# Macaron block: scores of query tiles 1 and 2 back to back, values beside the next pair's scores, both high parts on ScalarE

## The chip, the cores and the metric

One core of a Trainium2 chip. The metric is the device time of one execution in microseconds. TensorE (PE) multiplies and transposes, VectorE (DVE), ScalarE (ACT) and GpSimd (POOL) work elementwise, SyncE (SP) issues transfers. Each engine runs its own list of instructions in order, and semaphores tie the lists together.

## The reference

`x` holds 16 sequences of 512 tokens with 128 features. The reference computes

```
x = x + 0.5 * ffn(layernorm(x))
x = x + attn(layernorm(x))
x = x + 0.5 * ffn(layernorm(x))
```

`ffn` sends each token to the best of 8 experts (128 to 512 to 128, each with room for 1280 tokens). `attn` normalizes again, projects down to 64 for queries and 64 for keys and values, projects up to 16 heads of 64, rotates queries and keys by position, and returns `softmax(q k^T / 8) v` through an output projection, added to its input. All in float32.

## The kernel before

It has three stages: first experts, attention, second experts. The change lies in attention, which is 128 steps: `STEPS = BATCH * PAIRS`, for each of 16 sequences 8 head pairs, so step n has pair c = n % 8 of batch b = n // 8. Each engine has a function `pair(n)` that lists what it does in step n. There is no planner: the order within each `pair`, and the semaphores, set everything.

One step for one head pair (two heads, h = 0 and 1), on 512 queries in four tiles of 128, v = 0 to 3:

- **Preparing the next pair, n + 1.** TensorE `up` (L890) makes its query (z = 0) and key (z = 1) in PSUM bank 7. ScalarE `raw` (L646) copies each to `rope_t`. SyncE swaps odd and even rows by DMA. GpSimd `rotate` multiplies by cosine (L491), the swapped copy by sine (L496), adds (L500): `qk`. Then `high` rounds `qk` to the matmul type (`qh`): z = 0 on VectorE (L1264), z = 1 on ScalarE (L653). GpSimd `low` (L505) makes the rest, `ql = qk - qh`, first z = 0, then z = 1. The first `scores` of the next step wait for both.
- **Scores.** `scores(n, par, v)` (L902) adds three products, high by high, high by low and low by high, each for two heads. Tiles 0 and 2 use PSUM banks 0 and 1, tiles 1 and 3 use banks 2 and 3.
- **Softmax.** VectorE `maxima` (L1256) takes the negative maxima of both heads; ScalarE `exps` (L660) makes exponentials and their sums, one instruction for each head with a read of the accumulator.
- **Turning.** TensorE `turn` (L915) transposes the 128x512 exponentials of both heads in eight pieces into banks 4 and 5. ScalarE `evac` (L668) copies head 0 out to `pT`, VectorE `evac` (L1270) head 1. The next `turn` waits for both. `turn` of tile 3 runs in the next step.
- **Values.** `values(n, half)` (L930) multiplies by the values for half the queries: half 0 when tiles 0 and 1 are evicted, half 1 in the next step.
- **Closing the pair before, n - 1.** VectorE `recip` (L1276, L1282) inverts the sums, TensorE `spread` (L943) transposes them into bank 7, ScalarE `spread_out` (L676) copies that, VectorE `values_out` (L1292) scales the values, TensorE `project` (L951) multiplies by the output weights into bank 7, VectorE `add_out` (L1296) adds to `x`.

Bank 7 (`M_BANK`) is shared by `up`, `spread`, `project` and small extra products. Between them stand the extras: in step c of a batch, parts of the next batch's normalization and projections (`prep`: `l_add`, `l_sums`, `l_norm_again` and `l_norm` with four activations each, `l_plus`, `l_out`, ...) and of the previous batch's routing for the second experts (`route`: `later_rows` with four activations, `places`, `firsts`, `weights`, `counted`, ...).

TensorE's order in a step before: scores 0, up 0, turn 3 of n - 1, up 1, scores 1, values of n - 1 (half 1), turn 0, spread, scores 2, turn 1, project, scores 3, values of n (half 0), extras, turn 2.

Of the kernel before, what the change touches and what calls it, by code (L numbers as in the profile page):

```python
# [30 lines left out]
GT = SEQ // P  # L31
# [3 lines left out]
STEPS = BATCH * PAIRS  # L35
# [15 lines left out]
def macaron_kernel(nc, x_d, wd_d, wqk_d, wv_d, wo_d, lns_d, lnb_d, gw_d, gb_d, w1_d, b1_d, w2_d, b2_d,  # L51
# [5 lines left out]
    with ctx:  # L57
# [3 lines left out]
        def sem(name):  # L61
            return ctx.enter_context(nc.semaphore(name))
# [62 lines left out]
        qk = sb("qk", [P, 2, SEQ])  # L125
# [109 lines left out]
        a_cos = sem("a_cos")  # L235
        a_sin = sem("a_sin")
        a_sum = sem("a_sum")
        a_high = [sem("a_high0"), sem("a_high1")]
        a_low = sem("a_low")
        a_s = sem("a_s")  # L240
        a_max = sem("a_max")
# [156 lines left out]
        def _(pool):  # L398
# [83 lines left out]
            def rotate(n, par):  # L482

                g = nc.gpsimd

                def cos(z):
                    pool.wait_ge(a_raw, n * 2 + (z + 1))
                    if n >= 1:

                        pool.wait_ge(a_low, n * 2 + z - 1)  # L490
                    g.tensor_tensor(qk[:, z, :], rope_t[:, z, :], rope[:, 2 * z, :], ALU.mult).then_inc(a_cos, 1)  # L491

                def add(z):

                    pool.wait_ge(a_swap[z], n * 32 + 32)
                    g.tensor_tensor(rope_t[:, 2 + z, :], rope_t[:, 2 + z, :], rope[:, 2 * z + 1, :],  # L496
                                    ALU.mult).then_inc(a_sin, 1)
                    pool.wait_ge(a_cos, n * 2 + (z + 1))
                    pool.wait_ge(a_sin, n * 2 + (z + 1))
                    g.tensor_tensor(qk[:, z, :], qk[:, z, :], rope_t[:, 2 + z, :], ALU.add).then_inc(a_sum, 1)  # L500

                def low(z):

                    pool.wait_ge(a_high[z], n + 1)
                    g.tensor_tensor(ql[:, par, z, :], qk[:, z, :], qh[:, par, z, :].bitcast(F32), ALU.subtract  # L505
                                    ).then_inc(a_low, 1)

                cos(0)
                cos(1)
                add(0)  # L510
                add(1)
                low(0)
                low(1)

# [50 lines left out]
        def _(act):  # L565
# [79 lines left out]
                act.wait_ge(a_up, n * 2 + (z + 1))  # L645
                act.copy(rope_t[:, z, :], ps[:, M_BANK, :]).then_inc(a_raw, 1)  # L646

            def high(n):

                if n >= 2:  # L650
                    act.wait_ge(a_s, n * 4 - 4)
                act.wait_ge(a_sum, n * 2 + 2)
                act.copy(qh[:, n % 2, 1, :], qk[:, 1, :]).then_inc(a_high[1], 1)  # L653

            def exps(n, par, v):

# [7 lines left out]
            def evac(n, par, v):  # L664

                act.wait_ge(a_pv, n * 2 + 2)
                act.wait_ge(a_t, n * 8 + (2 * v + 5))
                act.copy(pT[:, par, 0, :, v * P:(v + 1) * P],  # L668
                         ps[:, T_BANK, :].rearrange("p (c q) -> p c q", c=GT)).then_inc(a_pTa, 1)

            def spread_out(n):

                if n >= 1:
                    act.wait_ge(a_o, n)
                act.wait_ge(a_bc, n + 1)
                act.copy(bcs[:, :], ps[:, M_BANK, :]).then_inc(a_bcs, 1)  # L676

            def pair(n):

                par, c, b = n % 2, n % PAIRS, n // PAIRS  # L680
                prep, route = b < BATCH - 1, b > 0

                if n + 1 < STEPS:
                    raw(n + 1, 0)
                if n >= 1:
                    evac(n - 1, 1 - par, GT - 1)
                exps(n, par, 0)
                if n + 1 < STEPS:
                    raw(n + 1, 1)

                exps(n, par, 1)
                evac(n, par, 0)
                if n >= 1:
                    spread_out(n - 1)
                if c == 2 and route:
                    later_rows(b - 1)
                if c == 3 and prep:
                    l_norm_again(b + 1)
                    l_norm(b + 1)
                if c == 5 and route:  # L700
                    exps_of_logits(ffn[1], b - 1)

                evac(n, par, 1)
                exps(n, par, 2)

                if n + 1 < STEPS:
                    high(n + 1)
                exps(n, par, 3)
                evac(n, par, 2)
                if c == 2 and route:  # L710
                    later_rows_T(b - 1)
                if c == 3 and route:
                    x_rows(b - 1)
                if c == 4 and prep:
                    l_hT_out(b + 1)
                if c == 6 and prep:
                    l_out_v(b + 1)

            f = ffn[0]

# [30 lines left out]
            l_out_v(0, S_BANK + 3)  # L751
            for z in range(2):
                raw(0, z)
            high(0)
            for n in range(STEPS):
                pair(n)
            evac(STEPS - 1, 1, GT - 1)
# [11 lines left out]
        def _(pe):  # L769
# [124 lines left out]
            def scores(n, par, v):  # L894
                if v == 0:

                    pe.wait_ge(a_low, n * 2 + 2)

                for k, (left, right) in enumerate(((qh, qh), (qh, ql), (ql, qh))):
                    for h in range(2):  # L900
                        r = h * DH
                        last = pe.matmul(ps[:, S_BANK + v % 2 * 2 + h, :], left[r:r + DH, par, 0, v * P:(v + 1) * P],  # L902
                                         right[r:r + DH, par, 1, :], start=(k == 0), stop=(k == 2))
                last.then_inc(a_s, 1)
# [67 lines left out]
            def pair(n):  # L972

                c, b = n % PAIRS, n // PAIRS
                prep, route = b < BATCH - 1, b > 0
                f = ffn[1]

                scores(n, n % 2, 0)
                if n >= 1:
                    freed(n - 1)  # L980
                if n + 1 < STEPS:
                    up(n + 1, 0)
                if n >= 1:
                    turn(n - 1, GT - 1)
                if n + 1 < STEPS:
                    up(n + 1, 1)

                scores(n, n % 2, 1)
                if n >= 1:
                    values(n - 1, 1)  # L990
                turn(n, 0)
                if n >= 1:
                    spread(n - 1, n + 1 < STEPS)

                scores(n, n % 2, 2)
                turn(n, 1)
                if n >= 1:
                    project(n - 1)

                scores(n, n % 2, 3)  # L1000
                values(n, 0)
                if n >= 1:
                    pe.wait_ge(a_add, n + 2)
                if c == 2 and route:
                    rows_T(f, b - 1, (b - 1) % 2 * 2, M_BANK)
                if c == 3 and route:
                    gate(f, b - 1, 0, M_BANK)
                if c == 4 and prep:
                    l_turn(b + 1, M_BANK)
                if c == 5 and prep:  # L1010
                    l_down(b + 1, M_BANK)
                if c == 6 and prep:
                    l_down_v(b + 1, M_BANK)
                if c == 7 and route:
                    count(f, b - 1, M_BANK)
                turn(n, 2)

            pe.wait_ge(s_early, 16 * N_EARLY)
            f = ffn[0]
# [52 lines left out]
        def _(dve):  # L1072
# [183 lines left out]
                nc.vector.tensor_reduce(negmax[:, v % 2, :], ps[:, S_BANK + v % 2 * 2:S_BANK + v % 2 * 2 + 2, :], AX,  # L1256
                                        ALU.max, negate=True).then_inc(a_max, 1)

            def high(n):

                if n >= 2:
                    dve.wait_ge(a_s, n * 4 - 4)
                dve.wait_ge(a_sum, n * 2 + 1)
                nc.vector.tensor_copy(qh[:, n % 2, 0, :], qk[:, 0, :]).then_inc(a_high[0], 1)  # L1264

            def evac(n, par, v):

                dve.wait_ge(a_pv, n * 2 + 2)
# [29 lines left out]
            def pair(n):  # L1298
# [6 lines left out]
                if n >= 1:  # L1305
                    evac(n - 1, 1 - par, GT - 1)
                    recip(n - 1, 1 - par)

                maxima(n, 1)
                if c == 0 and b > 1:  # L1310
                    places(f, b - 2)
                if c == 1 and route:
                    spreads(0, f.stat, b - 1, f.var)
                if c == 2 and prep:
                    l_sums(b + 1)
                if c == 4 and prep:
                    l_plus(b + 1)
                if c == 5 and route:
                    firsts(f, b - 1)
                if c == 6 and route:  # L1320
                    dve.wait_ge(f.row, b)
                    weights(f, b - 1, (b - 1) % 2 * 2)
                evac(n, par, 0)
                if n >= 1:
                    values_out(n - 1, 1 - par)

                maxima(n, 2)
                evac(n, par, 1)
                if n >= 1:
                    add_out(n - 1, (n - 1) // PAIRS)  # L1330
                if n + 1 < STEPS:
                    high(n + 1)

                maxima(n, 3)
                if c == 0 and route:
                    dve.wait_ge(a_add, n + 2)
                    sums(lambda j: xt(b - 1, j), 0, f.stat)
# [5 lines left out]
                    tops(f, b - 1)  # L1343
                if c == 5 and route:
                    hots(f, b - 1)
                evac(n, par, 2)
                if c == 3 and route:
                    logits(f, b - 1, M_BANK)
                if c == 5 and prep:
                    l_out(b + 1)  # L1350
                if c == 7 and route:
                    counted(f, b - 1, M_BANK)

            f = ffn[0]
            V.memset(carry[:, :], 0.0)
# [27 lines left out]
            l_out(0, S_BANK + 2)  # L1383
            l_plus(0)
            dve.sem_inc(a_add, 2)
            high(0)
            for n in range(STEPS):
                pair(n)
            recip(STEPS - 1, 1)
# [70 lines left out]
```

## Time and profile before

| | |
|---|---|
| runs | median 2444.3 us, 2442.73 to 2444.97 |
| profiled execution, its own time | 2444.12 us |
| its span, first to last instruction | 2442.3 us |
| mean granted TensorE clock | 0.98 |
| first scores of step 0, of step 127 | 328.69 us, 2216.13 us |

The span is a little shorter than the time of the same execution, which includes what lies around the instructions. The attention stage takes the stretch between the two last numbers, and a step some 15 us. Engine busy times are in the rows further down.

### The profile page before, as it was taken

The numbers are of one execution on the slowest core, as the hardware profiler recorded it, in microseconds if no ns is written. First come the engines' busy times: TensorE is split into PE (matmuls) and PEld (weight loads), VectorE is DVE, ScalarE is ACT, GpSimd is POOL, SyncE is SP. The second block draws the span as 40 slices with busy tenths as digits, with TensorE's granted clock in tenths as the row PEclk, the third lists the DMA queues.
The fourth block names the chain that finished last, engine by engine and source line by source line (L and its number), as shares of the span: only waits on it lengthen the run. The fifth ranks groups of instructions, "written<-read, shape, count | busy, mean of one in ns | idle before, by whom it ended". The sixth has DMA issues, their size and how long they took to land.

```text
span 2442.3 us, 45830 instructions
## 1 busy us (share of the span) xinstructions
PE 2218.8 (91%) x16032; PEld 1559.9 (64%) x16032; DVE 1651.6 (68%) x3188; ACT 1502.2 (62%) x3593; POOL 1720.0 (70%) x1702
## 2 busy tenths in 40 slices
PE   4499669999999999999999999999999999996896
PEld 4367446666666666666666666666666666664675
DVE  7434347777777777777777777777777777774343
ACT  4222247777777777776767676767676767674221
POOL 5735457777777878787877787878787878774344
PEclk9999879999999999999999999999999999998898
DMA  8254211111211111212121212121212121210431
GB/s 260 99 186 159 75 57 41 56 52 45 62 44 61 51 59 49 61 44 62 44 62 44 62 49 65 45 66 40 66 40 66 42 66 46 61 44 33 145 124 63
DMA packets 99379, 170.73 MB, mean 70 GB/s; under 512 B 17360, under 2 KB 35152, under 8 KB 98832
## 3 DMA queue, kind: packets, MB, share of 16 engines
q1 hardware_dynamic: 88912, 144.59, 18.5%
q0 software_dynamic: 10240, 23.22, 2.7%
q8 instruction: 130, 2.13, 0.4%
q14 instruction: 97, 0.79, 0.1%
HBM read 36.38 MB, written 47.48 MB: 34 GB/s over the span
## 4 chain that ended last, share of the span: by engine, by line
PE 68%; DVE 11%; POOL 6%; ACT 5%; issue 4%; DMA 1%; DVEq 0%; SPq 0%; ACTq 0%; POOLq 0%
PE ps L930 15%; PE ps L915 15%; PE ps L902 12%; PE ps L890 7%; PE ps L821 6%; PE ps L834 6%; POOL ql L505 4%; DVE arena L1270 3%; PE ps L943 2%; PE ps L951 2%; DVE negmax L1256 2%; DVE oT L1292 2%; DVE x L1296 2%; DVE qh L1264 1%; ACT bcs L676 1%
## 5 line engine op out<-in xcount | busy, mean ns | idle before, releaser
L660 ACT ACTIVATE probs<-ps,negmax 128x512 f32<-128x512 f32 x1024 | 696.2, 687 | 241.8 <-DVE negmax L1256 241.6
L1256 DVE TENSOR_REDUCE negmax<-ps 128x2 f32<-128x1024 f32 x512 | 624.0, 1219 | 49.1 <-PE ps L902 43.5
L1270 DVE COPY arena<-ps 128x512 f32<-128x512 f32 x512 | 352.8, 689 | 370.3 <-PE ps L915 370.2
L491 POOL TENSOR_TENSOR qk<-rope_t,rope 128x512 f32<-128x512 f32 x256 | 326.8, 1279 | 323.1 <-ACT rope_t L646 284.7
L915 PE MATMUL ps<-ident,probs 128*128 128x128 f32 x4096 | 549.3, 277 | 1.7 <-DVE carry L1146 1.1
L915 PEld LDWEIGHTS ps<-ident,probs 128*128 128x128 f32 x4096 | 453.8, 141 | 138.1 <-issue 118.6
L930 PE MATMUL ps<-arena,ckv 128*64 128x256 f32 x4096 | 498.6, 386 | 9.8 <-ACT arena L668 8.7
L930 PEld LDWEIGHTS ps<-arena,ckv 128*64 128x64 f32 x4096 | 271.9, 136 | 214.7 <-issue 88.0
L505 POOL TENSOR_TENSOR ql<-qk,qh 128x512 fp32r<-128x512 f32 x256 | 327.4, 1300 | 46.5 <-DVE qh L1264 46.5
L668 ACT COPY arena<-ps 128x512 f32<-128x512 f32 x512 | 299.5, 585 | 95.7 <-PE ps L915 95.1
L500 POOL TENSOR_TENSOR qk<-qk,rope_t 128x512 f32<-128x512 f32 x256 | 329.1, 1286 | 36.7
L496 POOL TENSOR_TENSOR rope_t<-rope_t,rope 128x512 f32<-128x512 f32 x256 | 333.0, 1301 | 1.3 <-DMA rope_t<-rope_t 1.1
L902 PE MATMUL ps<-qh 64*128 64x512 f32 x1024 | 256.2, 497 | 33.6 <-POOL ql L505 32.4
L646 ACT COPY rope_t<-ps 128x512 f32<-128x512 f32 x256 | 152.2, 595 | 183.9 <-PE ps L890 183.9
L890 PE MATMUL ps<-stack,wr 128*128 128x512 f32 x512 | 189.2, 451 | 34.0 <-DVE parts L1251 19.1
L660 ACT ACTIVATION_READ_ACCUMULATOR probs<-ps,negmax 128x1 f32 x1024 | 205.5, 201 | 0.0
L902 PE MATMUL ps<-ql,qh 64*128 64x512 f32 x1024 | 203.1, 393 | 0.0
L902 PE MATMUL ps<-qh,ql 64*128 64x512 f32 x1024 | 202.7, 392 | 0.0
L902 PEld LDWEIGHTS ps<-qh 64*128 64x128 f32 x1024 | 95.7, 183 | 143.9 <-issue 75.6
L821 PE MATMUL ps<-xT,w1s 128*128 128x512 f32 (+1 forms) x384 | 151.3, 538 | 12.3 <-ACT xT L632 12.3
L476 POOL DMA_INDIRECT out<-arena,oidx x80 | 77.3, 967 | 97.4 <-DVE arena L1211 75.4
L476 POOL DMA_INDIRECT expert_rows<-arena,oidx x80 | 76.8, 960 | 95.2 <-DVE arena L1214 48.9
(136 smaller groups left out, 2796.3 us busy)
## 6 DMA issues: line engine op xcount, KB each, us to landing
rope_t<-rope_t SPq DMA_DIRECT2D x512, 128.0 KB, 2.1
stack<-parts SPq DMA_DIRECT2D x64, 256.0 KB, 4.3
slot_rows<-zeros SPq DMA_DIRECT2D x8, 1290.0 KB, 8.4
arena<-slot_rows SPq DMA_DIRECT2D x16, 516.0 KB, 5.5
slot_rows<-zeros SPq DMA_DIRECT2D x1, 5200.0 KB, 22.1
arena<-slot_rows SPq DMA_DIRECT2D x16, 260.0 KB, 3.5
expert_rows<-zeros SPq DMA_DIRECT2D x16, 256.0 KB
w1s<-in_w SPq DMA_DIRECT2D x16, 256.0 KB, 4.3
```

What stands on the lines that cost most here:

```text
L491: g.tensor_tensor(qk[:, z, :], rope_t[:, z, :], rope[:, 2 * z, :], ALU.mult).then_inc(a_cos, 1)
L496: g.tensor_tensor(rope_t[:, 2 + z, :], rope_t[:, 2 + z, :], rope[:, 2 * z + 1, :], ALU.mult).then_inc(a_sin, 1)
L500: g.tensor_tensor(qk[:, z, :], qk[:, z, :], rope_t[:, 2 + z, :], ALU.add).then_inc(a_sum, 1)
L505: g.tensor_tensor(ql[:, par, z, :], qk[:, z, :], qh[:, par, z, :].bitcast(F32), ALU.subtract).then_inc(a_low, 1)
L660: act.activation(probs[:, v % 2 * 2 + h, :], ps[:, S_BANK + v % 2 * 2 + h, :], ACT.Exp, bias=negmax[:, v % 2, h:h + 1], accum_out=den[:, p ...
L668: act.copy(pT[:, par, 0, :, v * P:(v + 1) * P], ps[:, T_BANK, :].rearrange("p (c q) -> p c q", c=GT)).then_inc(a_pTa, 1)
L890: last = pe.matmul(ps[:, M_BANK, :], wr[:, z, c, :], stack[:, z, t, :], start=(t == 0), stop=(t == 1))
L902: last = pe.matmul(ps[:, S_BANK + v % 2 * 2 + h, :], left[r:r + DH, par, 0, v * P:(v + 1) * P], right[r:r + DH, par, 1, :], start=(k == 0) ...
L915: last = pe.transpose(ps[:, T_BANK + h, c * P:(c + 1) * P], probs[:, v % 2 * 2 + h, c * P:(c + 1) * P], ident[:, :])
L930: last = pe.matmul(ps[h * LAT:(h + 1) * LAT, O_BANK, q], ckv[:, b % 2, t, :], pT[:, par, h, t, q], start=(t == 0), stop=(t == GT - 1))
L1256: nc.vector.tensor_reduce(negmax[:, v % 2, :], ps[:, S_BANK + v % 2 * 2:S_BANK + v % 2 * 2 + 2, :], AX, ALU.max, negate=True).then_inc(a_m ...
L1270: nc.vector.tensor_copy(pT[:, par, 1, :, v * P:(v + 1) * P], ps[:, T_BANK + 1, :].rearrange("p (c q) -> p c q", c=GT)).then_inc(a_pTb, 1)
```

## The change

On TensorE, scores 2 move up behind scores 1 and get a wait of their own for the exponentials of tile 0, whose banks they overwrite. `spread` comes next, then turn 0, and only then the values of the pair before. The values of this pair's first half move behind turn 2, to the end of the step, next to the scores of the next. Order after: scores 0, up 0, turn 3 of n - 1, up 1, scores 1, scores 2, spread, turn 0, values of n - 1, turn 1, project, scores 3, extras, turn 2, values of n.

ScalarE writes both high parts; `high` leaves VectorE, and one semaphore takes the place of two. ScalarE's eviction of tile 3 of the pair before moves behind exponentials 0 and the second raw copy, `spread_out` moves ahead of exponentials 1, `l_norm` moves from c = 3 to c = 4, and the last eviction goes behind the extras. On VectorE, maxima 2 move up behind maxima 1; extras that stood between maxima 1 and eviction 0 now stand behind `values_out`; `l_plus` moves from c = 4 to c = 5 behind maxima 3, `weights` also behind maxima 3; the extras that stood behind maxima 3 in c = 0 to 5 come ahead of it; the last eviction is last.

```diff
                 def low(z):
-                    pool.wait_ge(a_high[z], n + 1)
+                    pool.wait_ge(a_high, n * 2 + (z + 1))
...
# ScalarE
-            def high(n):
+            def high(n, z):
                 if n >= 2:
                     act.wait_ge(a_s, n * 4 - 4)
-                act.wait_ge(a_sum, n * 2 + 2)
-                act.copy(qh[:, n % 2, 1, :], qk[:, 1, :]).then_inc(a_high[1], 1)
+                act.wait_ge(a_sum, n * 2 + (z + 1))
+                act.copy(qh[:, n % 2, z, :], qk[:, z, :]).then_inc(a_high, 1)
...
-                if n >= 1:
-                    evac(n - 1, 1 - par, GT - 1)
                 exps(n, par, 0)
                 if n + 1 < STEPS:
                     raw(n + 1, 1)
+                if n >= 1:
+                    evac(n - 1, 1 - par, GT - 1)
+                    spread_out(n - 1)
                 exps(n, par, 1)
                 evac(n, par, 0)
-                if n >= 1:
-                    spread_out(n - 1)
...
                 if c == 3 and prep:
                     l_norm_again(b + 1)
+                if c == 4 and prep:
                     l_norm(b + 1)
...
                 if n + 1 < STEPS:
-                    high(n + 1)
+                    for z in range(2):
+                        high(n + 1, z)
                 exps(n, par, 3)
-                evac(n, par, 2)
...
+                evac(n, par, 2)
# TensorE
+                if v == 2:
+                    pe.wait_ge(a_exp, n * 8 + 2)
...
                 scores(n, n % 2, 1)
+                scores(n, n % 2, 2)
+                if n >= 1:
+                    spread(n - 1, n + 1 < STEPS)
+                turn(n, 0)
                 if n >= 1:
                     values(n - 1, 1)
-                turn(n, 0)
-                if n >= 1:
-                    spread(n - 1, n + 1 < STEPS)
-                scores(n, n % 2, 2)
                 turn(n, 1)
...
                 scores(n, n % 2, 3)
-                values(n, 0)
...
                 turn(n, 2)
+                values(n, 0)
# VectorE
                 maxima(n, 1)
+                maxima(n, 2)
+                evac(n, par, 0)
+                if n >= 1:
+                    values_out(n - 1, 1 - par)
                 if c == 0 and b > 1:
                     places(f, b - 2)
...
-                if c == 4 and prep:
-                    l_plus(b + 1)
                 if c == 5 and route:
                     firsts(f, b - 1)
-                if c == 6 and route:
-                    dve.wait_ge(f.row, b)
-                    weights(f, b - 1, (b - 1) % 2 * 2)
-                evac(n, par, 0)
-                if n >= 1:
-                    values_out(n - 1, 1 - par)
-                maxima(n, 2)
                 evac(n, par, 1)
                 if n >= 1:
                     add_out(n - 1, (n - 1) // PAIRS)
-                if n + 1 < STEPS:
-                    high(n + 1)
-                maxima(n, 3)
...
-                evac(n, par, 2)
+                maxima(n, 3)
+                if c == 5 and prep:
+                    l_plus(b + 1)
+                if c == 6 and route:
+                    dve.wait_ge(f.row, b)
+                    weights(f, b - 1, (b - 1) % 2 * 2)
...
+                evac(n, par, 2)
```

## Rows read from the trace of the kernel before

**Rows 1.** The page's first part: busy us, share of the span, instructions.
```profile
PE 2218.8 (91%) x16032; PEld 1559.9 (64%) x16032; DVE 1651.6 (68%) x3188; ACT 1502.2 (62%) x3593; POOL 1720.0 (70%) x1702
```
**Rows 2.** The waits, 343 to 2216 us: waiter, releaser, total us, times, longest.
```profile
PEld ps L902 <- POOL ql L505: 42.1, 82, 1.2
```
**Rows 3.** Timeline of PE: first scores of steps 56 to 64; start, us, instruction.
```profile
1162.31 0.50 PE L902 MATMUL ps<-qh 64*128 64x512 f32 x2
...
1176.70 0.50 PE L902 MATMUL ps<-qh 64*128 64x512 f32 x2 [0.27 <-POOL ql L505]
...
1191.36 0.50 PE L902 MATMUL ps<-qh 64*128 64x512 f32 x2 [0.73 <-POOL ql L505]
...
1205.65 0.50 PE L902 MATMUL ps<-qh 64*128 64x512 f32 x2
...
1235.88 0.50 PE L902 MATMUL ps<-qh 64*128 64x512 f32 x2 [0.28 <-POOL ql L505]
...
1251.00 0.50 PE L902 MATMUL ps<-qh 64*128 64x512 f32 x2
...
1267.10 0.50 PE L902 MATMUL ps<-qh 64*128 64x512 f32 x2
...
1281.30 0.50 PE L902 MATMUL ps<-qh 64*128 64x512 f32 x2
```
**Rows 4.** Timeline of PE inside step 63 (c = 7).
```profile
1270.12 0.50 PE L902 MATMUL ps<-qh 64*128 64x512 f32 x2
...
1270.69 0.39 PE L902 MATMUL ps<-qh,ql 64*128 64x512 f32 x2
1271.02 1.95 PE L930 MATMUL ps<-arena,ckv 128*64 128x256 f32 x16
1272.89 1.09 PE L915 MATMUL ps<-ident,probs 128*128 128x128 f32 x8
1273.83 0.60 PE L943 MATMUL ps<-ident,rdx 128*128 128x128 f32 x4
...
1275.25 1.09 PE L915 MATMUL ps<-ident,probs 128*128 128x128 f32 x8
```
**Rows 5.** Timeline of ACT in the same step.
```profile
1268.82 0.59 ACT L646 COPY rope_t<-ps 128x512 f32<-128x512 f32 x1 [1.13 <-PE ps L890]
...
1269.78 0.70 ACT L660 ACTIVATE probs<-ps,negmax 128x512 f32<-128x512 f32 x1
...
1271.03 0.22 ACT L660 ACTIVATION_READ_ACCUMULATOR probs<-ps,negmax 128x1 f32 x1
1271.12 0.60 ACT L646 COPY rope_t<-ps 128x512 f32<-128x512 f32 x1
...
1275.99 0.59 ACT L668 COPY arena<-ps 128x512 f32<-128x512 f32 x1 [0.89 <-PE ps L915]
...
1278.47 0.62 ACT L653 CAST qh<-qk 128x512 fp32r<-128x512 f32 x1
```
**Rows 6.** Timeline of DVE in the same step.
```profile
1268.11 1.23 DVE L1256 TENSOR_REDUCE negmax<-ps 128x2 f32<-128x1024 f32 x1
...
1278.13 0.54 DVE L1264 CAST qh<-qk 128x512 fp32r<-128x512 f32 x1
```
**Rows 7.** Timeline of POOL in the same step.
```profile
1271.80 1.27 POOL L491 TENSOR_TENSOR qk<-rope_t,rope 128x512 f32<-128x512 f32 x1 [0.97 <-ACT rope_t L646]
...
1278.75 2.50 POOL L505 TENSOR_TENSOR ql<-qk,qh 128x512 fp32r<-128x512 f32 x2 [0.36 <-DVE qh L1264]
```
**Rows 8.** Timeline of PE at the start of step 62 (c = 6).
```profile
1253.24 0.73 PE L890 MATMUL ps<-stack,wr 128*128 128x512 f32 x2 [1.28 <-DVE parts L1251]
```
**Rows 9.** Timeline of PE in step 59 (c = 3).
```profile
1217.32 0.44 PE L930 MATMUL ps<-arena,ckv 128*64 128x256 f32 x2 [0.58 <-ACT arena L668]
```
**Rows 10.** Timeline of ACT in step 59.
```profile
1213.61 1.65 ACT L604 ACTIVATE xh<-x,shift,rst 128x128 f32<-128x128 f32 x4
```
**Rows 11.** Timeline of DVE in step 64 (c = 0).
```profile
1287.52 1.18 DVE L1151 TENSOR_SCALAR route<-route 128x4 f32<-128x4 f32 x1
```

More of the change, by code:

```diff
@@ L237, in macaron_kernel @@
         a_sum = sem("a_sum")
-        a_high = [sem("a_high0"), sem("a_high1")]
+        a_high = sem("a_high")
         a_low = sem("a_low")
@@ L753, in _ @@
                 raw(0, z)
-            high(0)
+            for z in range(2):
+                high(0, z)
             for n in range(STEPS):
@@ L1257, in maxima @@
                                         ALU.max, negate=True).then_inc(a_max, 1)
[L1259 to L1264, printed above, removed]
             def evac(n, par, v):
@@ L1385, in _ @@
             dve.sem_inc(a_add, 2)
-            high(0)
             for n in range(STEPS):
```

## The prediction

> **What bounds the kernel now.** First the page's busy times: TensorE 91% of 2442.3 us, GpSimd 70%, VectorE 68%, ScalarE 62% [rows 1]. TensorE's ends are modelled, so the share alone does not say that it never waits. The waits of the attention stage say how often it does: the weight load of `scores` waits 82 times, 42.1 us, for GpSimd's `low` [rows 2]. Then I read one batch, eight steps (one head pair each, c = 0 to 7), by the start of each step's first scores [rows 3]. 118.99 us pass from 1162.31 to 1281.30: 14.39 and 14.66 us for c=0 and 1, 14.29 for c=2, 30.23 for c=3 and 4, 15.12 for c=5, 16.10 for c=6, 14.20 for c=7. The batches before and after repeat this, so 16 of them make 1,887 us, and all of the change lies there. The brackets show idle time ahead of the first scores, 0.27, 0.73 and 0.28 us, released by `low`; two more holes inside steps are 1.28 us ahead of `up` in c=6 (VectorE's `l_out`) [rows 8] and 0.58 us ahead of `values` in c=3 (ScalarE's late eviction) [rows 9].
>
> Step c=7 has least extra work, so I take it as the plain step and count from its first scores (1267.10 = 0). Inside it TensorE runs from block to block [rows 4], yet it closes on a loop through the other engines. The first raw copy starts at 1.72 [rows 5], maxima 1.01 to 2.24 [rows 6], then the last eviction of the previous pair on ScalarE, exponentials from 2.68, second raw copy 4.02 to 4.62 [rows 5]. GpSimd takes that at 4.70 and needs 6.95 us to the start of `low`, of which 0.36 are idle for VectorE's `high` (1278.13 + 0.54, GpSimd starts at 1278.75) [rows 6, 7]. Both `low` take 2.50, to 14.15 [rows 7]; the next scores start 0.05 later, at 14.20 [rows 3]. A semaphore's passage is thus 0.05 to 0.08 us.
>
> **What the change does to the plain step.** *Second raw copy.* With the eviction moved behind it, exponentials start when the maxima are there: 2.24 + 0.08 = 2.32, not 2.68; the raw copy that feeds them by then has ended (1.72 + 0.59 = 2.31, [rows 5]). From the start of the exponentials to the raw copy is 1.34 [rows 5], so the copy ends at 4.26 and GpSimd gains 0.36. Its four operations then end at 4.34 + 6.95 - 0.36 = 10.93.
>
> *Scores 1 and 2.* Scores 1 start at 3.02; 0.57 later the last of their three terms starts and 0.33 after that the next block, 0.90 in all [rows 4]. Back to back, scores 2 could follow after 0.57 plus one inner spacing (0.57/2 = 0.28 on average) to 0.90: 3.87 to 3.92. The new wait for exponential 0 is met when its second accumulator is read, 1271.03 + 0.22 - 1269.78 = 1.47 after its start [rows 5]: 2.32 + 1.47 + 0.06 = 3.85. So this wait costs about nothing, but only just: whatever delays the exponentials moves scores 2, and behind the waiting instruction on TensorE stand `spread`, `turn 0`, `values`, everything. I take 3.85. The weight load then can't run ahead, so I give no gain for adjacency; the other end is 0.1 us a step (the 0.33 becoming 0.23 or less), 13 us in all.
>
> *On to turn 1.* `spread` at 3.85 + 0.90 = 4.75. It needs the raw copy (4.26: there) and VectorE's reciprocals, whose place ahead of maxima 1 doesn't move; maxima 0 end at 2.24, and an eviction and three short operations after them should be through by 4.75, where no row of mine says it. `spread` is half as many transposes as `turn` (0.94, [rows 4]): 0.47, `turn 0` at 5.22. It needs the moved eviction: ScalarE 4.15 to 4.75. There. The switch from transposes to `values` is not in this trace; from below it is that of `turn` to `spread` (0.94 for the block), from above that of scores to the next block, 0.2 us more. I take 1.02, `values` at 6.24, `turn 1` 1.87 later [rows 4] at 8.11, against 8.15 now (1275.25). Meanwhile ScalarE copies `spread_out` at 5.44, exponentials 1 at 5.9, eviction 0 at 7.25 to 7.85: `turn 1` needs that eviction, so 0.2 us are to spare.
>
> *Both high parts on ScalarE.* VectorE loses 0.54 us a step, which nothing there needs; ScalarE gains one cast of 0.62 [rows 5, 6]. Eviction 1 follows `turn 1` by 0.74 (1275.25 to 1275.99): 8.85, to 9.44 at most; exponentials 2 take 1.34 until the next operation, so high 0 starts at 10.68 to 10.78 and ends by 11.40. That is 0.1 later than GpSimd's 10.93 wants it plus the present 0.36: `low` starts at 11.45 (now 11.65), both end at 13.95, and the next scores could start at 13.9 to 14.05 (switches at either end). TensorE itself: from `turn 1` to the end of the step are 6.05 us now, with its count and its wait; the same blocks in another order give 14.0 at most. **Plain step: 13.95 against 14.20.** The cast is hidden under nothing: it now stands on the path, and the gain of 0.25 is what the earlier eviction and the earlier wait leave after it.
>
> **The batch, term by term.** *c=6:* `l_out` no longer stands behind the last eviction of VectorE, which came after the last `turn`; with `turn 2` before `values 0`, it runs in the step before. The 1.28 us hole goes: 14.82. *c=3 and 4:* eight activations stood ahead of eviction 1 in c=3 (four take 1.65, [rows 10]); now four in each. They delay eviction 1, so `high`, by about 0.4 (1.65 less the 1.0 us from eviction 0 to 1 that is idle, and less pipelining): c=4 14.35; c=3 loses its hole of 0.58 and is 14.9. Sum 29.25. *c=2:* the same four activations now sit on the path: 14.35, 0.06 worse. *c=5:* the wait from c=4 goes but `l_plus` is added: 14.9. *c=7:* with its count 14.0. *c=1:* its wait of 0.73 shrinks by the 0.25 and as much again because `l_add` on VectorE now mostly precedes `low`: 14.15. *c=0:* `places` moves from ahead of eviction 0 to between `values_out` and eviction 1, and TensorE's `turn 2` now waits for `add_out` behind it. One of its operations on 128x4 numbers takes 1.18 us [rows 11], as long as a GpSimd operation (1.27 in [rows 7]), so it was blocked by one. If it is blocked again, c=0 is 15.3; if it fits into the gap between two GpSimd operations, 14.15. I take 14.6.
> Sum: 14.6 + 14.15 + 14.35 + 29.25 + 14.9 + 14.82 + 14.0 = 116.07 against 118.99, so 2.9 us a batch. Fourteen batches are like this one; the first and the last have half of the extras: 14 x 2.9 + 3.5 = 44 us. The profiled execution lasts 2444.12 us by its own time, 0.2 below the median of the runs: **2400 us.**
>
> The lock named for c=0 has a rule beside it. The Trainium skill, SBUF — State Buffer, section Who interferes with whom, says that VectorE and GpSimd share one port pair that is held for a whole instruction, and that whoever issues first makes the other wait fully. The 1.18 us of rows 11 agree. By that rule alone every VectorE operation with two SBUF inputs that is moved beside `low` would cost up to a GpSimd operation; the rival below prices it from rows.
>
> **Rivals.**
> *The lock gives part of it back.* `l_plus` (c=5) now stands between maxima 3 and `l_out`, at 12.7, where both `low` run. If it just misses the change-over it waits for 1.27, `l_out` ends that much later and `up` of c=6 waits again: up to 1.28 x 14 = 18 us. With c=0 at 15.3 (0.7 x 14 = 10 us): 2418 to 2437. For it: rows 11, and c=0 is nearly even. Against: at 12.7 one `low` is just ending.
> *ScalarE's order becomes the loop: slower.* `spread_out` now stands ahead of exponentials 1, and these ahead of eviction 0, on which `turn 1` waits. All of that hangs on scores 2, hence on exponentials 0. Slack is 0.2 us; the gain per step is 0.36 on average (2.9/8). If `spread_out` releases exponentials 1 more than 0.2 + 0.36 = 0.56 us later than I reckon, the step is longer than now; at 0.8 us late it costs 0.24 x 128 = 31 us: 2475. For it: two slacks below 0.25 in a row. Against: each duration in that chain has a row.
> *No net change.* The same, stopping at about 0.5: 2439 to 2449.
> *TensorE alone.* If `high` comes early enough and the adjacency is worth its 0.1 or more, steps close on TensorE at 13.7: another 0.2 x 128 = 26 us, 2374.
>
> **Chances.** Forecast (2384 to 2418) 0.46, the lock 0.22, TensorE alone 0.08, no net change 0.08, slower 0.16. Within 0.2% (about what a measurement of this kernel can tell from no change, 4.9 us) is 0.08; faster 0.76; slower 0.16. Eight in ten: 2376 to 2442, which leaves out the slower rival and the tail of the fast one. Within the forecast alone, 2384 to 2418.
>
> **What would show it.** First scores follow one another at 14.0 in c=7 and near 14.8 in c=6; no idle time ahead of `up` in c=6 nor ahead of `values` in c=3. Second raw copy ends at 4.3 after the first scores. Scores 2 start 0.8 to 0.9 after scores 1, with no wait of note for the exponentials. GpSimd's `low` waits 0.5 us for ScalarE's `high`, in place of 0.36 for VectorE's. I am wrong if scores 2 start well after 3.9, if `turn 1` waits for ScalarE's eviction 0, if `low` starts after 11.7, or if c=0 grows past 15.

## The result: 2390 us, and the profile after

The changed kernel takes 2390.45 us (median, 2389.83 to 2392.97) against 2444.43 before: ratio 0.9782, 95% interval 0.9765 to 0.9799, 54 us less. 2400 with 2376 to 2442 had been forecast. The page first: busy us with the share of the span, then the shares of the chain that ended last.

```profile
PE 2216.5 (93%) x16032; PEld 1563.8 (65%) x16032; DVE 1549.2 (65%) x3060; ACT 1546.6 (65%) x3721; POOL 1712.2 (72%) x1702
...
PE 86%; POOL 3%; DVE 2%; ACT 2%; issue 1%; DMA 1%; SPq 0%; DVEq 0%; ACTq 0%; POOLq 0%
```

TensorE's work is the same (2218.8 us in [rows 1]), in a shorter span, and its share of the chain was 68% before; the cast has gone from VectorE to ScalarE. The first scores of the same eight steps and of the next, on PE's timeline:

```profile
1138.75 0.50 PE L905 MATMUL ps<-qh 64*128 64x512 f32 x2
...
1152.73 0.50 PE L905 MATMUL ps<-qh 64*128 64x512 f32 x2
...
1166.67 0.50 PE L905 MATMUL ps<-qh 64*128 64x512 f32 x2
...
1181.04 0.50 PE L905 MATMUL ps<-qh 64*128 64x512 f32 x2
...
1195.83 0.51 PE L905 MATMUL ps<-qh 64*128 64x512 f32 x2
...
1210.22 0.50 PE L905 MATMUL ps<-qh 64*128 64x512 f32 x2
...
1225.48 0.50 PE L905 MATMUL ps<-qh 64*128 64x512 f32 x2
...
1240.26 0.51 PE L905 MATMUL ps<-qh 64*128 64x512 f32 x2
...
1254.39 0.50 PE L905 MATMUL ps<-qh 64*128 64x512 f32 x2
```

No bracket is left, against three in [rows 3]: no step of this batch opens with recorded idle time. Over the whole stage the first scores still stand idle for `low` 2 times, 0.8 us (53 times, 22.4 us before); their weight load still waits for it 91 times, 38.0 us. This batch takes 115.64 us where the one of [rows 3] took 118.99. Its c=5 (15.26) is a long one; the table gives, in us, the median step of batches 2 to 13, worked out from such starts, and the sum of the eight, with the runs told below.

```
kernel                        c=0   c=1   c=2   c=3   c=4   c=5   c=6   c=7   batch
before                       14.38 14.66 14.30 15.47 14.77 15.12 16.10 14.20  119.0
changed                      13.99 13.94 14.38 14.79 14.38 14.82 14.79 14.10  115.2
eviction ahead again     E1  14.37 14.30 14.76 15.17 14.76 15.19 15.17 14.48  118.2
before, extras moved     E2  14.23 14.67 14.30 15.40 14.66 14.78 14.77 14.23  117.0
before, eviction later   E3  15.12 15.39 15.17 16.28 15.16 15.67 16.85 14.95  124.6
values joined            E4  16.03 15.14 15.66 15.60 14.56 18.08 16.03 14.23  125.3
high 0 on VectorE        E5  14.01 14.26 14.34 14.82 14.35 15.76 14.80 14.14  116.5
scores 2 apart           E6  14.54 14.56 14.88 15.32 14.86 15.35 15.33 14.63  119.5
values 0 ahead           E7  13.91 13.92 14.39 14.80 14.39 14.82 14.94 14.11  115.3
extras behind            E9  14.01 13.93 14.40 14.80 14.39 14.98 14.80 14.11  115.4
both of these            E10 14.13 13.94 14.39 14.81 14.40 14.83 16.04 14.10  116.6
joined, scores 3 early   E11 13.75 14.70 14.63 14.52 14.16 15.38 15.22 13.90  116.3
the same, extras moved   E12 13.75 13.90 14.16 14.51 14.16 14.63 15.13 13.90  114.1
```

Step c=7 on PE, from `up 1`, beside [rows 4]:

```profile
1242.64 0.73 PE L890 MATMUL ps<-stack,wr 128*128 128x512 f32 x2
1243.30 0.50 PE L905 MATMUL ps<-qh 64*128 64x512 f32 x2
...
1244.10 0.50 PE L905 MATMUL ps<-qh 64*128 64x512 f32 x2
...
1245.00 0.66 PE L946 MATMUL ps<-ident,rdx 128*128 128x128 f32 x4
1245.49 1.04 PE L918 MATMUL ps<-ident,probs 128*128 128x128 f32 x8
1246.46 1.95 PE L933 MATMUL ps<-arena,ckv 128*64 128x256 f32 x16
1248.34 1.09 PE L918 MATMUL ps<-ident,probs 128*128 128x128 f32 x8
```

Scores 2 start 0.80 after scores 1 and 3.84 after the step's start (1240.26; 3.85 was reckoned), `turn 1` at 8.08 (8.11). ScalarE and GpSimd in the same step, beside [rows 5] and [rows 7]:

```profile
1242.00 0.59 ACT L646 COPY rope_t<-ps 128x512 f32<-128x512 f32 x1 [1.90 <-PE ps L890]
1242.60 0.69 ACT L660 ACTIVATE probs<-ps,negmax 128x512 f32<-128x512 f32 x1
...
1243.85 0.20 ACT L660 ACTIVATION_READ_ACCUMULATOR probs<-ps,negmax 128x1 f32 x1
1243.94 0.58 ACT L646 COPY rope_t<-ps 128x512 f32<-128x512 f32 x1
1244.41 0.60 ACT L668 COPY arena<-ps 128x512 f32<-128x512 f32 x1
...
1250.90 1.17 ACT L653 CAST qh<-qk 128x512 fp32r<-128x512 f32 x2
```
```profile
1244.60 1.28 POOL L491 TENSOR_TENSOR qk<-rope_t,rope 128x512 f32<-128x512 f32 x1 [0.60 <-ACT rope_t L646]
...
1251.60 2.52 POOL L505 TENSOR_TENSOR ql<-qk,qh 128x512 fp32r<-128x512 f32 x2 [0.24 <-ACT qh L653]
```

Exponentials 0 start at 2.34 (2.68 before), the raw copy ends at 4.26, both `low` end at 13.86, 0.27 ahead of the next scores at 14.13. The two waits of the attention stage that bear on this, waiter, releaser, total us, times, longest:

```profile
POOL ql L505 <- ACT qh L653: 51.5, 94, 1.3
...
PEld ps L905 <- ACT probs L660: 35.0, 126, 0.6
```

The weight load of scores 2 waits for exponentials 0 in nearly every step, 0.28 us each. Yet the matmul follows scores 1 after 0.80, and inside scores the terms follow after 0.23 (1243.64 to 1243.87): the wait ends about when the matmul could start.

### The profile page after: what moved, and what is told of

The parts are those of the page before. It is cut to its first block, busy times and chain, and to the rows that moved or that the text cites. A ratio compares the mean times of both kernels' runs of the same rounds, so it can differ in the third digit from the quotient of the medians.

```text
span 2388.6 us, 45830 instructions
## 1 busy us (share of the span) xinstructions
PE 2216.5 (93%) x16032; PEld 1563.8 (65%) x16032; DVE 1549.2 (65%) x3060; ACT 1546.6 (65%) x3721; POOL 1712.2 (72%) x1702
## 4 chain that ended last, share of the span: by engine, by line
PE 86%; POOL 3%; DVE 2%; ACT 2%; issue 1%; DMA 1%; SPq 0%; DVEq 0%; ACTq 0%; POOLq 0%
PE ps L933 19%; PE ps L918 19%; PE ps L905 18%; PE ps L890 7%; PE ps L821 6%; PE ps L834 6%; PE ps L954 5%; PE ps L946 3%; POOL ql L505 1%; PE ps L809 1%; PE ps L867 1%; PE ps L782 1%; POOL slot_rows L463 1%; PE ps L872 1%; ACT probs L660 1%
## 5 line engine op out<-in xcount | busy, mean ns | idle before, releaser
L1258 DVE TENSOR_REDUCE negmax<-ps 128x2 f32<-128x1024 f32 x512 | 613.9, 1219 | 255.3 <-PE ps L905 253.7
L918 PE MATMUL ps<-ident,probs 128*128 128x128 f32 x4096 | 541.9, 276 | 4.8 <-DVE x L1291 2.2
L918 PEld LDWEIGHTS ps<-ident,probs 128*128 128x128 f32 x4096 | 460.1, 141 | 95.7 <-ACT arena L668 50.1
L496 POOL TENSOR_TENSOR rope_t<-rope_t,rope 128x512 f32<-128x512 f32 x256 | 327.1, 1278 | 10.5 <-DMA rope_t<-rope_t 10.0
L1287 DVE TENSOR_TENSOR oT<-ps,bcs 128x512 f32<-128x512 f32 x128 | 88.5, 692 | 157.8 <-PE ps L933 154.7
L653 ACT CAST qh<-qk 128x512 fp32r<-128x512 f32 x256 | 150.5, 631 | 18.7 <-POOL qk L500 18.4
```

The costliest lines, as they stand in the source:

```text
L918: last = pe.transpose(ps[:, T_BANK + h, c * P:(c + 1) * P], probs[:, v % 2 * 2 + h, c * P:(c + 1) * P], ident[:, :])
```

## Experiments

All are timed beside the kernel before; ratios are against it.

**E1: the changed kernel with ScalarE's eviction ahead again.**

```diff
+                if n >= 1:
+                    evac(n - 1, 1 - par, GT - 1)
                 exps(n, par, 0)
                 if n + 1 < STEPS:
                     raw(n + 1, 1)
                 if n >= 1:
-                    evac(n - 1, 1 - par, GT - 1)
                     spread_out(n - 1)
```

> The changed kernel with one move undone: ScalarE's eviction of the last tile of the pair before stands ahead of exponentials 0 again. Theory (the early exponentials pay for the early scores 2): exponentials 0 start 0.36 us later, scores 2 and all behind them wait by the same, 0.36 x 128 = 46 us, so 2430 to 2440 us, with idle time ahead of scores 2 released by ScalarE. Rival (TensorE's new order is the gain by itself): 2390 to 2396.

Measured 2436.29 us, 0.9967 (0.9953 to 0.9982). Scores 2 follow scores 1 after 1.17 in place of 0.80 in all eight steps, every step is about 0.37 longer, and the wait for exponentials has grown:

```profile
PEld ps L906 <- ACT probs L660: 82.9, 127, 1.4
```

So 46 of the 54 us hang on this one move. That does not make it their only source, as E3 shows. What the single moves give back when undone (46 here, 64 in E6, 18 in E10, 16 in E5) adds up to far more than 54, so these are not shares of it.

**E2: the kernel before, with its last evictions behind the extras, on ScalarE and VectorE.**

```diff
                 exps(n, par, 3)
-                evac(n, par, 2)
                 if c == 2 and route:
                     later_rows_T(b - 1)
...
                     l_out_v(b + 1)
+                evac(n, par, 2)
...
-                evac(n, par, 2)
                 if c == 3 and route:
                     logits(f, b - 1, M_BANK)
                 if c == 5 and prep:
                     l_out(b + 1)
                 if c == 7 and route:
                     counted(f, b - 1, M_BANK)
+                evac(n, par, 2)
```

> The kernel before with one part of the change: the last evictions of ScalarE and VectorE stand behind the extras of their step. My prediction put the end of the hole in c=6 down to turn 2 coming ahead of values 0. Theory now: the place of the eviction alone is enough, the hole of 1.28 us in c=6 goes, with 0.36 in c=5 and some 0.1 in c=0, 3 and 4, together 1.5 to 2.0 us a batch, 2413 to 2421 us. Rival (as the prediction had it, TensorE's order is needed too): 2440 to 2446.

Measured 2414.42 us, 0.9877 (0.9861 to 0.9894). c=6 falls from 16.10 to 14.77 with TensorE's order untouched. 30 us were to be had in the old kernel by moving two lines.

**E3: the kernel before, with only ScalarE's eviction later.**

```diff
-                if n >= 1:
-                    evac(n - 1, 1 - par, GT - 1)
                 exps(n, par, 0)
                 if n + 1 < STEPS:
                     raw(n + 1, 1)
+                if n >= 1:
+                    evac(n - 1, 1 - par, GT - 1)
```

> The kernel before with one other part: ScalarE's eviction of the last tile behind exponentials 0 and the second raw copy, nothing else. Theory: GpSimd gets the second raw copy 0.36 us earlier, low starts 0.24 earlier, and the steps that end on GpSimd (c=0, 1, 4 and in part 7) get shorter by it; the others don't. 0.8 us a batch, 2430 to 2434 us. Rival (GpSimd's chain is not what ends a step): 2443 to 2446.

Measured 2533.66 us, 1.0367 (1.035 to 1.0384): both theories missed. In the old order `values` of the pair before stand right behind scores 1 and read what this eviction writes. PE and ACT of step c=7:

```profile
1314.04 0.87 PE L930 MATMUL ps<-arena,ckv 128*64 128x256 f32 x6 [0.80 <-ACT arena L668]
```
```profile
1313.38 0.60 ACT L668 COPY arena<-ps 128x512 f32<-128x512 f32 x1
```

The eviction ends at 1313.98 and `values` start 0.06 later, 0.88 us late in this step, 0.75 to 0.88 in the median of every c. I had asked who waits for GpSimd, not who waits for the eviction. In the changed kernel scores 2, `spread` and `turn 0` stand between, 2.4 us, so the late eviction costs nothing there.

**E6: the changed kernel with scores 2 apart from scores 1.**

```diff
                 scores(n, n % 2, 1)
-                scores(n, n % 2, 2)
                 if n >= 1:
                     spread(n - 1, n + 1 < STEPS)
                 turn(n, 0)
+                scores(n, n % 2, 2)
                 if n >= 1:
                     values(n - 1, 1)
```

> The changed kernel with scores 2 behind spread and turn 0, not beside scores 1; values of the pair before come next, as in the changed kernel. Theory (adjacency is worth one change of block kind, 0.1 us a step): 12 us, 2400 to 2406. Rival (scores back to back are the main gain): 2425 to 2444.

Measured 2454.61 us, 1.0048 (1.0031 to 1.0065): 64 us slower than the changed kernel, and the theory and the rival both missed. Adjacency as such is worth what was said, 0.09 (scores 1 take 0.89 to the next block when it is another kind, 0.80 when it is scores). But scores 2 also fill TensorE's time until the second raw copy has freed bank 7 for `spread`:

```profile
1277.06 0.66 PE L946 MATMUL ps<-ident,rdx 128*128 128x128 f32 x4 [0.30 <-ACT rope_t L646]
```
```profile
PEld ps L946 <- ACT rope_t L646: 94.8, 126, 1.0
```

`spread` starts 1.27 after scores 1 (1275.79), 0.38 later than it could. And VectorE's eviction 0, which stands behind maxima 2, comes late for `turn 1`: `values` take 2.04 until then, not 1.88. That makes 0.09 + 0.38 + 0.16 = 0.63. In the plain step `turn 0` takes 0.05 more (1.02 against 0.97), `turn 1` and `project` together 0.16 less (0.90 and 0.99 against 0.96 and 1.09), which leaves the 0.5 us by which each step is longer. So only a small part of the 64 us is adjacency, and some of it is VectorE's order, which was left as it is.

**E5: the changed kernel with high 0 on VectorE**, as before behind `add_out`, with the two semaphores.

```diff
                 if n >= 1:
                     add_out(n - 1, (n - 1) // PAIRS)
+                if n + 1 < STEPS:
+                    high(n + 1)
...
-                    for z in range(2):
-                        high(n + 1, z)
+                    high(n + 1)
```

> The changed kernel with high 0 back on VectorE, behind add_out, and high 1 alone on ScalarE. Theory (the cast costs the path about the same on either engine, the move itself gains nothing): low starts within 0.1 us of where it does now, 2387 to 2396 us. Rival (VectorE free of the cast, and of its blocking by GpSimd, is part of the gain): 0.2 to 0.4 us a step back, 2415 to 2440.

Measured 2406.41 us, 0.9853 (0.9837 to 0.9869), 16 us back and between the two. The plain step is the same (c=0, 2, 3, 6, 7 within 0.04); c=5 costs 0.94 and c=1 0.32. In c=1 both `low` take 2.88 (2.54 in the changed kernel), and the next scores stand idle 0.33 for them. DVE and POOL at the end of step 60, c=4:

```profile
1211.92 0.42 DVE L1264 CAST qh<-qk 128x512 fp32r<-128x512 f32 x1
1212.25 0.18 DVE L1105 TENSOR_REDUCE route<-lg 128x4 f32<-128x32 f32 x1
1212.47 1.27 DVE L1106 TENSOR_TENSOR ra<-lg,route 128x32 f32<-128x32 f32 x1
1213.66 1.21 DVE L1256 TENSOR_REDUCE negmax<-ps 128x2 f32<-128x1024 f32 x1
```
```profile
1212.42 2.50 POOL L505 TENSOR_TENSOR ql<-qk,qh 128x512 fp32r<-128x512 f32 x2 [0.39 <-DVE qh L1264]
```

The cast pushes a 128x32 operation of `tops` to 0.05 us behind the start of `low`, and it takes 1.27 (0.19 in the changed kernel, where in this step it comes first). Maxima 3 are late, exponentials 3 too, ScalarE's `l_hT_out` behind them holds bank 7, and `up` of c=5 waits:

```profile
1217.14 0.73 PE L888 MATMUL ps<-stack,wr 128*128 128x512 f32 x2 [0.74 <-ACT xT L611]
```

**E7, E9 and E10: the values and the extras.** E7 is the changed kernel with values 0 back behind scores 3.

```diff
                 scores(n, n % 2, 3)
+                values(n, 0)
...
                 turn(n, 2)
-                values(n, 0)
```

> The changed kernel with values 0 back behind scores 3, ahead of the extras and turn 2. Theory (what TensorE has to do stays the same, and nothing waits for eviction 2 before turn 3 of the next step): within 0.1 us a step, 2386 to 2402. Rival (the values hide the wait of turn 2 or of the first scores): 2410 to 2435.

E9 is the changed kernel with the extras behind the last evictions (the edit of E2 backwards), E10 has both edits.

> The changed kernel with the extras back behind the last evictions of ScalarE and VectorE. Theory (turn 2 ahead of values 0 and the eviction behind the extras are two ways to the same end, either is enough): 2388 to 2397 us, no hole ahead of up in c=6. Rival (only the place of the eviction removes the holes, as the run with that alone suggests): 2412 to 2422.

> The changed kernel with the extras back behind the last evictions and values 0 back ahead of the extras and turn 2. Theory (either of the two removes the holes, without both they are back): 1.28 us in c=6, 0.36 in c=5 and some more, 2410 to 2420 us. Rival (the holes go with the early scores 2 in any case): 2386 to 2394.

Measured: E7 2387.43 us, 0.9777 (0.9761 to 0.9794); E9 2389.71, 0.9780 (0.9764 to 0.9796); E10 2408.68, 0.9861 (0.9845 to 0.9878). The first two are the changed kernel's time within the intervals; E10 is a little below its range. Only with both back does c=6 go to 16.04, and its waits have the row that they had before:

```profile
PE ps L890 <- DVE parts L1253: 19.2, 15, 1.3
```

Either move frees bank 7 in time. Values beside the next pair's scores gain nothing of their own.

**E4 and E8: values joined.** Both halves of the values of n - 1 behind `turn 0`; on ScalarE exponentials 2 and high 0 ahead of eviction 1. E8 also lets each matmul of values take all 512 queries, 16 instructions in place of 32.

```diff
                 if n >= 1:
+                    values(n - 1, 0)
                     values(n - 1, 1)
                 turn(n, 1)
...
                 turn(n, 2)
-                values(n, 0)
...
                 evac(n, par, 0)
+                exps(n, par, 2)
+                if n + 1 < STEPS:
+                    high(n + 1, 0)
...
                 evac(n, par, 1)
-                exps(n, par, 2)
                 if n + 1 < STEPS:
-                    for z in range(2):
-                        high(n + 1, z)
+                    high(n + 1, 1)
```

> A further version of the changed kernel: both halves of the values of the pair before stand together behind turn 0, exponentials 2 come ahead of eviction 1 on ScalarE, high 0 right behind them, high 1 behind eviction 1. Theory (the changed kernel is bound by TensorE in all steps, and each change from one kind of block to another costs 0.1 to 0.2 us there): one change less, 0.19 us a step, and 0.4 less in c=2 and c=4, 2358 to 2368 us. Rival (the loop over ScalarE and GpSimd still ends the steps): no faster than the changed kernel, 2388 to 2410.

> As the version with joined values, but each values matmul takes all 512 queries, 16 instructions in place of 32. Theory (the matmuls stream, the weight loads run beside them): within 0.1 us a step of the joined version, 2350 to 2368. Rival (the loads of weights set the pace of values): 0.4 us a step less, 2310 to 2325.

Measured: E4 2530.39 us, 1.0352 (1.0334 to 1.0369); E8 2540.11, 1.0396 (1.0379 to 1.0414), both more than 160 us outside what was expected. The joined values take 3.60 us, not twice 1.88, so the saving is there; and 3.58 with 512 columns: the loads of weights do not set their pace. But scores 3 come too late, exponentials 3 with them, and ScalarE's eviction 2, which stands behind these, holds up `turn 3` in the next step. That is TensorE's largest wait of E4's attention stage:

```profile
PE ps L919 <- ACT arena L668: 58.3, 62, 1.9
```

`up` waits for ScalarE as well, 28.1 us in all for `l_hT_out` and less for others. One such place, where the last of exponentials 3 starts 0.2 us into the next step:

```profile
1310.85 0.68 ACT L660 ACTIVATE probs<-ps,negmax 128x512 f32<-128x512 f32 x1
...
1311.51 0.37 ACT L617 COPY ckv<-ps 128x256 f32<-128x256 f32 x1
```
```profile
1311.93 0.73 PE L891 MATMUL ps<-stack,wr 128*128 128x512 f32 x2 [0.32 <-ACT ckv L617]
```

The first scores of that step start at 1310.65. The mean granted clock of both runs is 0.97, 0.98 elsewhere; over 343 to 1200 and 1200 to 2140 us it is 0.98 and 0.99 in E4 and 1.00 in the changed kernel. An estimate from these means: 1.5% of the stage, at most some 30 of the 140 us by which E4 is above the changed kernel. No run separates it from the waits.

**E11 and E12: scores 3 early.** From E4, scores 3 right behind the joined values (with a wait for exponentials 1), then `turn 1`, `project`, `turn 2`, extras; maxima 3 ahead of eviction 1. On ScalarE high 1 goes ahead of eviction 1 (not in c=3) and eviction 2 right behind exponentials 3; on VectorE eviction 2 goes ahead of the last extras; in c=0 and 1 TensorE no longer waits for `add_out` there. E12 also moves VectorE's extras into its idle time ahead of `values_out`, `sums` from c=0 to c=1. The main lines of the edits:

```diff
                     values(n - 1, 1)
+                scores(n, n % 2, 3)
                 turn(n, 1)
                 if n >= 1:
                     project(n - 1)
-                scores(n, n % 2, 3)
+                turn(n, 2)
... E12, VectorE
                 evac(n, par, 0)
+                if c == 0 and b > 1:
+                    places(f, b - 2)
+                ... (sums, spreads, l_add, l_sums, tops, firsts, hots, l_plus, weights)
                 if n >= 1:
                     values_out(n - 1, 1 - par)
+                maxima(n, 3)
                 evac(n, par, 1)
```

> A further version: values of the pair before joined behind turn 0 as in the first joined version, but scores 3 right behind them, then turn 1, project, turn 2, and the extras last; maxima 3 ahead of eviction 1 on VectorE. Theory (the first joined version lost because scores 3 came too late and exponentials 3 ran into the next step; TensorE saves a change of block kind, 0.2 us a step): plain step 13.7, 2358 to 2384 us. Rival (ScalarE's order can't follow, as before): slower than the changed kernel, 2400 or more.

> The second joined version, with VectorE's extras moved into the time between eviction 0 and values_out, where its trace shows VectorE idle for 3 us. Theory (the plain step of 13.7 us was reached, and what the second joined version lost in c=0, 1, 2 and 5 was VectorE's extras delaying add_out and eviction 2): 2370 to 2380 us, with the hole ahead of up in c=6 left. Rival (those extras are blocked by GpSimd in their new place and delay values_out, hence scores 3 and project): 2390 or more.

Measured: E11 2399.22 us, 0.9822 (0.9805 to 0.9838), a miss for the sum though its least disturbed step is 13.75 (c=0); E12 2368.18 us, 0.9691 (0.9678 to 0.9705), 2 us below its range, 22 us below the changed kernel and the fastest here. PE of step 56 of E12:

```profile
1121.11 3.67 PE L936 MATMUL ps<-arena,ckv 128*64 128x256 f32 x32
1124.71 0.50 PE L908 MATMUL ps<-qh 64*128 64x512 f32 x2
```

What is left is a hole in c=6, since `l_down` now comes last in c=5:

```profile
1101.38 0.73 PE L893 MATMUL ps<-stack,wr 128*128 128x512 f32 x2 [0.62 <-DVE parts L1256]
```

## Why the prediction was right, and where it missed

The forecast was 44 us, measured are 54; the early exponentials and the removed holes are as forecast, two terms were mis-sized, one cause was too narrow, and in the plain step the cast is not on the path.

- **Plain step.** 13.95 was reckoned; undisturbed steps take 13.91 to 13.94 (c=1 in the table). Each step of the working has its row: exponentials 2.32 (2.34), raw copy to 4.26 (4.26), scores 2 at 3.85 (3.84), `turn 1` 8.11 (8.08), `low` at 11.45 (11.34). E1 shows that the earlier exponentials carry it. One link was wrong: the cast was said to stand on the path through `low`, but in c=7 `low` ends 0.27 ahead of the next scores. Only at the ends of c=1, 2 and 4 do they start 0.05 after it in the median, as in four of eight steps before; there both paths end together.
- **c=0, the term that missed.** 14.6 was a middle between 14.15 and 15.3, according to whether `places` would be blocked twice. It is 13.99. DVE of step 56 after, beside [rows 11]:

```profile
1147.63 0.66 DVE L1152 TENSOR_TENSOR pos<-pos,hot 128x32 f32<-128x32 f32 x1
1148.33 0.17 DVE L1153 TENSOR_SCALAR route<-route 128x4 f32<-128x4 f32 x1
```

  The first is blocked, the second (1.18 before) fits into the gap. `up` at its start, 0.18 us late before because of `counted`, is on time as well, which I had left out. 0.6 us in the median step. That the place of `places` does this is read from the rows; no run undoes it, or the moves of `l_norm` and `l_plus`, alone.
- **c=1.** 14.15 reckoned, 13.94: `l_add` hardly lengthens `low` here, 2.54 for both against 2.95 before and 2.51 undisturbed. 0.2 in the median step.
- **The sum.** Medians leave out the long steps, so I take means over batches 1 to 14. There c=0 is 0.47 and c=1 0.18 below the forecast, the others together 0.15 above, and the batch is 115.58, not 116.07. The batch before is 119.11, not 118.99. So 3.5 us a batch in place of 2.9, some 9 us over fourteen, and the first and the last batch save 4.3 in place of 3.5: the 10 us by which the forecast was high.
- **c=2 to 7.** Reckoned 14.35, 29.25, 14.9, 14.82, 14.0; measured 14.38, 29.17, 14.82, 14.79, 14.10.
- **The holes.** That c=6 is cured because `turn 2` comes ahead of values 0 is half of it: E2 cures it without, E9 without the other, E10 shows that one of the two is needed.
- **The cast.** E5 shows that its engine neither gains nor loses in the plain step; that VectorE "needs nothing" of its 0.54 us was wrong in two steps (E5), 16 us.
- **Adjacency** was priced at nothing to 0.1 us and is 0.09. What the early scores 2 do besides, cover for the raw copy and for the late eviction, the working used without pricing it: 0.38 us a step in E6 for the raw copy, 0.75 to 0.88 in E3, in the old order, for the eviction.
- **The rivals.** ScalarE's order did not become the loop. The weight load of `turn 1` has a wait for eviction 0 on record in nearly every step (48.6 us, 126 times), but the eviction ends 0.18 ahead of the matmul, which follows `values` after 1.88 in all steps of the stage but one (2.03). The lock gave nothing back: `l_plus` takes 0.67 to 0.90 in c=5 (1.33 in its old place) and `low` beside it 2.95, yet the next scores start 0.55 after `low`. TensorE alone, at 13.7, was not reached by this change; E12 takes less than its 2374 in all, but with the joined values, another order.
- **Two numbers of the working.** 1,887 us is the time between the first scores of steps 0 and 127; sixteen batches of 118.99 are 1,904. The two prices of the lock, 18 and 10 us, reach 2428, and nothing in the working leads to its upper end of 2437. Neither enters the sum.

## What to carry to other kernels

Before an operation is moved later in one engine's queue, list everyone who reads its result, not only those who profit: the same late eviction costs 90 us with `values` behind it (E3) and is worth 46 where other work stands between (E1). When several moves come together, undo each one alone: here two were two ways to one end (E9, E10), and one that looked like the headline gained nothing (E7). A block of work that is moved forward can be worth more as a cover than by what it saves itself.

## What the runs showed of the hardware that was not expected

A semaphore held up the weight load of scores 2 by 0.28 us in 126 steps without moving its matmul. On TensorE a change of block kind costs what can be counted: 0.09 between scores and another kind, 0.16 for one values block less (3.60 against 3.76). Whether a small VectorE operation takes 0.19 or 1.27 us went with 0.1 us of timing: the operation of `tops` starts 0.05 before GpSimd's second `low` in the kernel before and takes 0.19, and 0.05 after the first in E5 and takes 1.27, each in all 15 batches that have it.
